# A graph layer over 4096 nodes: x of five of eight groups is loaded transposed, and mean and 1/std are applied elsewhere

## The chip, the core and the metric

The kernel runs on one core of a Trainium2 chip. The metric is the device time of one execution in microseconds. The engines are TensorE (PE: matmuls; its weight loads are listed as PEld), VectorE (DVE), ScalarE (ACT), GpSimd (POOL) and SyncE (SP); SP, ACT and POOL can issue transfers, which run on 16 DMA engines.

## What is computed

x is 4096 x 256, adj is 4096 x 4096 of 0 and 1.

```python
h = jnp.maximum(_layernorm(x, axis=-1), 0.0)          # (x - m) / sqrt(v + eps), no gain
mask = (adj > 0).astype(x.dtype)
deg = jnp.sum(mask, axis=1, keepdims=True)
agg = mask @ h / jnp.maximum(deg, 1.0)
combined = concatenate([h @ W_self + b_self, agg @ W_nb + b_nb], axis=-1)
out = x + relu(combined @ W_comb + b_comb)
```

The kernel folds the weights first, wn = W_nb W_comb[256:] and ws = W_self W_comb[:256]. Then each row of h is needed twice: as z = h wn, which the mask multiplies, and as s = h ws, which is added to the result.

## The kernel before, in words

The 4096 rows of x are 8 groups of 512 (`GROUPS`, `COLS`), a group being four tiles of 128 rows; a group's tile of x is 128 partitions x 1024. The large product mask @ z is done with Strassen's scheme: seven products in place of eight, with sums of mask quadrants (DVE, `a_side`) and of z parts (DVE, `b_side`: four operations; T1 to T4). z is split into a high and a low 16-bit part (ACT `take_high`, then DVE `take_low`, into `ops`).

The output columns are five blocks of widths 256, 512, 512, 512, 256, worked through in 32 units; a unit takes two steps of adj, each 1 MB, loaded by SP into one of `RAWS` = 4 slots of `raw` and turned into 16-bit masks by an ACT sigmoid (`convert`). Block 0 (units 0 to 3) is done while the groups are being prepared (`sum_group`, L780); from unit 4 on PE runs the products of blocks 1 to 4 back to back (`product`, L801).

The change concerns the preparation of the groups. For a group g, before:

- DVE `take_moments` (L459): four bn_stats over the rows of x.
- POOL `normaliser` (L292 to L319): sums, a power of -1/2 (L304), two Newton steps, giving rstd and shift = -mean * rstd per row. (Group 0's is on DVE.)
- ACT `normalise` (L364): four relu(x * rstd + shift), one for each tile of 128 rows, in place.
- PE `transpose_h` (L736): eight 128 x 128 transposes into two PSUM banks; DVE `take_ht` (L492) copies them to `h_t`, of which there are two, used in turn.
- PE `make_z` (L747, 16 matmuls), then, after the transposes of the next group, `make_s` (L756, 2 x 4 matmuls: h_t is the moving operand, so s comes out transposed, with the rows of x along the free axis).
- ACT `take_z` (L373) copies z to `parts`; ACT `take_s` (L383) copies s with the bias added over the x tile `xs`.
- From g = 3 on (`LAG`) PE then does `sum_group(g - 3)`: block 0's seven products with the operands of an earlier group.

Each engine works its list in the order written. PE waits before each `make_s` until `take_z` has emptied the bank it shares. ACT's list for a group is `take_z(g)`, `normalise(g + 2)`, `take_high(g)`, `take_s(g)`, then the conversions in `CONVERSIONS[g]`. DVE's is `b_side(g)`, `take_ht(g + 1)`, `take_moments(g + 4)`, `take_low(g)`, and for some groups an `a_side` (`SUMS`). At the end `add_self` (L609, L612) scales each quarter of a block by 1/deg and adds s, and `finish` applies relu and adds x; SP and POOL store. POOL also sends 1/deg through DRAM to all partitions (`rd_dram`, L345 and L350).

## Time and profile before

| | us |
|---|---|
| median of 3 runs | 282.93 (282.86 to 286.51) |
| the profiled execution | 283.24 |
| its span | 281.5 |

| engine | busy us | share of the span |
|---|---|---|
| PE | 273.7 | 97% |
| DVE | 228.8 | 81% |
| ACT | 179.4 | 64% |
| POOL | 60.9 | 22% |

A row of the profile names engine, line of the kernel, operation, output and input tiles and their shapes, with a count. Matmul ends are modelled, so PE's busy share is not its distance from its peak. DMA-issuing instructions are not counted as busy. The chain is followed back from the last instruction to what released it at each step.

### The profile page before, as it was taken

How to read it: one execution, taken by the hardware profiler on the slowest of the kernel's cores; microseconds unless marked ns; L12 is line 12 of the kernel's file. 1: busy time of each engine (PE TensorE's matmuls, PEld its weight loads, DVE VectorE, ACT ScalarE, POOL GpSimd, SP SyncE). 2: the span in 40 equal slices, each digit the busy share in tenths (PEclk: the TensorE clock that was granted, in tenths of full speed). 3: DMA queues.
4: the chain of work that ended last, by engine and by line, in shares of the span. 5: the costliest groups of instructions: out<-in, count | busy, mean ns of one | idle time of the engine just before them, and what ended most of it. 6: DMA issues, size and time to landing. Idle time of an engine off the chain costs nothing.

```text
span 281.5 us, 4029 instructions
## 1 busy us (share of the span) xinstructions
PE 273.7 (97%) x1508; PEld 167.1 (59%) x1508; DVE 228.8 (81%) x401; ACT 179.4 (64%) x152; POOL 60.9 (22%) x163
## 2 busy tenths in 40 slices
PE   8999797999999999999999999999999999999994
PEld 8877664866866874444444444444444444468883
DVE  3786778778864879689969889998979999699876
ACT  2538977998764865585658656665865566585140
POOL 2478988860000211001011000101000000200000
PEclk9999999999999999999999999999999999999999
DMA  7996044137433499999999999999999999993022
GB/s 250 415 423 259 0 149 151 41 119 289 171 129 149 147 365 321 395 424 428 404 392 360 411 421 405 399 346 415 403 419 421 412 388 375 419 380 154 37 95 96
DMA packets 14404, 82.86 MB, mean 294 GB/s; under 512 B 1776, under 2 KB 2288, under 8 KB 6192
## 3 DMA queue, kind: packets, MB, share of 16 engines
q1 hardware_dynamic: 11808, 73.93, 66.9%
q0 software_dynamic: 2576, 8.67, 7.8%
q8 instruction: 12, 0.20, 0.3%
q14 instruction: 8, 0.07, 0.1%
HBM read 78.38 MB, written 4.21 MB: 293 GB/s over the span
## 4 chain that ended last, share of the span: by engine, by line
PE 79%; POOL 8%; DVE 3%; issue 3%; DMA 3%; ACT 3%; SPq 0%; DVEq 0%
PE bank L801 58%; PE bank L780 9%; PE bank L756 6%; PE bank L747 5%; DMA xs<-x_nat 3%; POOL guess L304 2%; PE bank L736 1%; POOL square_sum L294 1%; DVE w_all L609 1%; ACT xs L364 1%; ACT mask L394 1%; POOL newton_a L308 1%; POOL newton_a L314 1%; POOL newton_b L311 1%; DVE w_all L612 1%
## 5 line engine op out<-in xcount | busy, mean ns | idle before, releaser
L801 PE MATMUL bank<-mask,ops 128*128 128x512 f16 (+1 forms) x896 | 171.1, 352 | 0.0
L394 ACT ACTIVATE mask<-raw,steep_bias 128x2048 f16<-128x2048 int32 x64 | 125.5, 1997 | 45.5 <-PE bank L801 37.0
L801 PEld LDWEIGHTS bank<-mask,ops 128*128 128x128 f16 x896 | 87.4, 98 | 82.1 <-issue 0.6
L527 DVE TENSOR_TENSOR mask<-mask 128x1024 f16<-128x1024 f16 x32 | 22.0, 686 | 14.9 <-ACT mask L394 14.9
L756 PE MATMUL bank<-h_t,w_all 128*128 128x512 f32 x64 | 29.2, 597 | 3.0 <-ACT parts L373 3.0
L780 PE MATMUL bank<-mask,ops 128*128 128x256 f16 x224 | 25.4, 273 | 0.0
L747 PE MATMUL bank<-w_all,h_t 128*128 128x256 f32 x112 | 25.3, 379 | 0.0
L780 PEld LDWEIGHTS bank<-mask,ops 128*128 128x128 f16 x224 | 21.8, 98 | 5.2 <-issue 2.9
L355 POOL DMA_DIRECT2D out<-parts x12 | 6.5, 546 | 85.0 <-DVE parts L622 85.0
L747 PEld LDWEIGHTS bank<-w_all,h_t 128*128 128x128 f32 x112 | 21.0, 190 | 4.0 <-issue 0.7
L532 DVE TENSOR_TENSOR mask<-mask 128x1024 f16<-128x1024 f16 x32 | 22.2, 693 | 1.1
L528 DVE TENSOR_TENSOR mask<-mask 128x1024 f16<-128x1024 f16 x32 | 21.9, 683 | 0.0
L530 DVE TENSOR_TENSOR mask<-mask 128x1024 f16<-128x1024 f16 x32 | 21.9, 683 | 0.0
L364 ACT ACTIVATE xs<-xs,shift,rstd 128x256 f32<-128x256 f32 x32 | 16.6, 592 | 6.1 <-POOL shift L319 6.1
L756 PEld LDWEIGHTS bank<-h_t,w_all 128*128 128x128 f32 x64 | 11.5, 190 | 14.6 <-issue 11.0
L543 DVE TENSOR_TENSOR counts<-counts,counts_pair 128x1024 f16<-128x1024 f16 x27 | 18.7, 692 | 0.9
L539 DVE TENSOR_TENSOR counts_pair<-mask 128x1024 f16<-128x1024 f16 x27 | 18.7, 692 | 0.9
L521 DVE TENSOR_TENSOR ops<-parts,ops 128x1792 f16<-128x1792 f32 x8 | 16.2, 2020 | 3.7 <-ACT ops L379 3.7
L379 ACT CAST ops<-parts 128x1792 f16<-128x1792 f32 x8 | 13.4, 1678 | 5.3 <-DVE parts L516 5.3
L459 DVE BATCH_NORM_STATS2 moments<-xs 128x6 f32<-128x256 f32 x32 | 11.1, 411 | 3.5 <-DMA xs<-x_nat 3.5
L373 ACT COPY parts<-bank 128x512 f32<-128x512 f32 x14 | 7.9, 581 | 6.4 <-PE bank L747 6.4
L383 ACT ACTIVATE xs<-bank,bias 128x512 f32<-128x512 f32 x16 | 10.2, 678 | 2.5 <-PE bank L756 1.7
(113 smaller groups left out, 212.3 us busy)
## 6 DMA issues: line engine op xcount, KB each, us to landing
raw<-adj_t SPq DMA_DIRECT2D x64, 1024.0 KB, 8.0
xs<-x_nat SPq DMA_DIRECT2D x8, 512.0 KB, 10.1
parts<-x_t POOLq DMA_DIRECT2D x3, 1024.0 KB, 8.9
out<-parts POOLq DMA_DIRECT2D x8, 256.0 KB, 6.6
h_t<-rd_dram POOLq DMA_DIRECT2D x3, 512.0 KB, 8.2
out<-parts SPq DMA_DIRECT2D x4, 256.0 KB, 2.1
mask<-w_own SPq DMA_DIRECT2D x1, 515.0 KB, 6.3
mask<-w_near SPq DMA_DIRECT2D x1, 512.0 KB, 4.1
```

Source lines behind the costliest of these rows:

```text
L364: nc.scalar.activation(xs[:, g, k * D:(k + 1) * D], xs[:, g, k * D:(k + 1) * D], ACT.Relu, bias=shift[:, g, k:k + 1], scale=rstd[:, g, k:k ...
L394: nc.scalar.activation(mask[:, u % RING, A11:A22 + 1, s * COLS:(s + 1) * COLS], raw[:, step % RAWS, :].rearrange("p (q n) -> p q n", q=4), ...
L527: nc.vector.tensor_tensor(m[:, S1], m[:, A21], m[:, A22], ALU.add).then_inc(s1_ready, 1)
L528: nc.vector.tensor_tensor(m[:, S3], m[:, A11], m[:, A21], ALU.subtract).then_inc(s3_ready, 1)
L530: nc.vector.tensor_tensor(m[:, S2], m[:, S1], m[:, A11], ALU.subtract).then_inc(s2_ready, 1)
L532: nc.vector.tensor_tensor(m[:, S4], m[:, A12], m[:, S2], ALU.subtract).then_inc(s4_ready, 1)
L539: nc.vector.tensor_tensor(target[:, :, :], m[:, S1:S4 + 1, 0:COLS], m[:, S1:S4 + 1, COLS:2 * COLS], ALU.add).then_inc(pair_counted, 1)
L543: nc.vector.tensor_tensor(counts[:, :, :], counts[:, :, :], counts_pair[:, :, :], ALU.add).then_inc(counted, 1)
L747: last = nc.tensor.matmul(turn_bank(6 * g + 2 + side)[:, s * D:(s + 1) * D], h_t[:, g % 2, c, q * P:(q + 1) * P], w[:, c, :], start=(c == ...
L756: last = nc.tensor.matmul(s_bank(g, half)[:, :], ws[:, c, half * P:(half + 1) * P], h_t[:, g % 2, c, :], start=(c == 0), stop=(c == KC - 1))
L780: last = nc.tensor.matmul(product_out(0, p), ops[:, o, 2 * g + s, part, :], mask[:, u % RING, slot, left:left + HALF], start=(g == 0 and s ...
L801: last = nc.tensor.matmul(product_out(b, p), ops[:, o, t, part, :], mask[:, u % RING, slot, left:left + WIDTHS[b]], start=(t == 0 and part ...
```

## The change

Groups 0 to 2 stay as they were. For groups 3 to 7 (`LATE` = 3):

- SP loads x twice: as rows into `raw` slots 1 to 3 (`x_rows`, for the moments only) and transposed (`x_turned`, prepared by the host) into `xs`. The order of SP's loads changes, and steps 1 to 3 of adj wait until the moments that were read from their slot are taken.
- DVE `means` makes -mean of groups 3 and 4 together (`LATER` = 5), and of 5 to 7 together. ACT `store_means` stores them to `mean_dram`, 4 bytes per piece. POOL `add_mean` issues a DMA that reads the group's 512 means for every partition and adds them to `xs` (`accum_op`).
- ACT `make_h`: one relu over 128 x 1024. The result is the transposed (x - mean) after relu, without 1/std; PE reads it directly, with no transposes and no `take_ht`.
- POOL `late_normaliser` works out 1/std of the five groups in one pass. ACT `take_z` scales z by it, a [128, 1] operand for each tile of rows, in four activations. For s, where rows lie along the free axis, ACT `store_rstd` stores it to `rstd_dram`, POOL `spread_rstd` brings it to all partitions (`rstd_wide`, in `h_t`), and DVE `take_s` multiplies. The bias is no longer added there; `add_self` adds it.
- PSUM banks: z of a late group is in banks 4 and 5, s in 6 and 7; s of group 2 in banks 2 and 3. The waits of `make_z` and `make_s`, the order of ACT's and DVE's lists, `CONVERSIONS` and `SUMS` change with it.

The diff, cut to its core:

```diff
-CONVERSIONS = ((), (0,), (1,), (2,), (3, 4), (5, 6), (7,), (8, 9))
-SUMS = {2: 0, 4: 1, 5: 2}
+LATE = 3
+LATER = 5
+CONVERSIONS = ((), (0,), (1,), (2, 3), (4,), (5,), (6, 7), ())
+SUMS = {2: 0, 4: 1, 6: 2, 7: 3}
...
+        x_rows = [xs[:, g, :] for g in range(LATE)] + [raw_half(1 + (g - LATE) // 2, (g - LATE) % 2)
+                                                       for g in range(LATE, GROUPS)]
+        rstd_wide = h_t[:, :, :, :].rearrange("p r c n -> p (r c) n")
...
+        def z_bank(g, side):
+            return turn_bank(6 * g + 2 + side) if g < LATE else bank[4 + side]
+
         def s_bank(g, half):
-            return bank[half] if g == 0 else turn_bank(6 * g + 6 + half)
+            if g in (0, 2):
+                return bank[g + half]
+            return turn_bank(6 * g + 6 + half) if g < LATE else bank[6 + half]
+
+        def h_of(g):
+            return h_t[:, g % 2] if g < LATE else xs[:, g, :].rearrange("p (c n) -> p c n", c=KC)
+
+        def rstd_slot(g):
+            return (g - LATE + 2) % 4
...
             def load_x(g):
-                sp.dma_start(xs[:, g, :], x_nat[g]).then_inc(x_landed[g], 16)
+                sp.dma_start(x_rows[g], x_nat[g]).then_inc(x_landed[g], 16)
+
+            def load_turned(g):
+                sp.dma_start(xs[:, g, :], x_turned[g - LATE]).then_inc(turned_landed[g], 16)
...
             load_x(0)
             sp.dma_start(near, w_near).then_inc(near_landed, 16)
             sp.dma_start(own_w, w_own).then_inc(own_landed, 16)
-            for g in range(1, 4):
+            for g in range(1, 6):
                 load_x(g)
+            load_turned(3)
             load_raw(0)
-            load_x(4)
+            load_x(6)
+            load_x(7)
+            load_turned(4)
+            sp.wait_ge(moments_ready, 5)
             load_raw(1)
-            load_x(5)
+            load_turned(5)
+            sp.wait_ge(moments_ready, 7)
             load_raw(2)
-            load_x(6)
+            load_turned(6)
+            sp.wait_ge(moments_ready, 8)
             load_raw(3)
-            load_x(7)
+            load_turned(7)
             for step in range(RAWS, 2 * UNITS):
                 load_raw(step)
             for b in (BLOCKS - 2, BLOCKS - 1):
...
+            def late_normaliser():
+                pool.wait_ge(moments_ready, GROUPS)
+                late = slice(LATE, GROUPS)
+                m = moments[:, late]
+                nc.gpsimd.tensor_tensor(late_a[:, late], m[:, :, :, 1], m[:, :, :, 4], ALU.subtract)
+                nc.gpsimd.tensor_tensor(late_b[:, late], m[:, :, :, 2], m[:, :, :, 5], ALU.add).then_inc(late_sums_ready, 1)
+                pool.wait_ge(late_sums_ready, 1)
+                nc.gpsimd.tensor_scalar(late_var[:, late], late_b[:, late], 1.0 / D, EPS, ALU.mult, ALU.add)
...
+                nc.gpsimd.tensor_tensor(late_var[:, late], late_a[:, late], late_var[:, late],
+                                        ALU.add).then_inc(late_var_ready, 1)
+                pool.wait_ge(late_var_ready, 1)
+                pool.wait_ge(late_half_ready, 1)
+                nc.gpsimd.tensor_tensor(late_guess[:, late], late_var[:, late], late_half[:, late],
+                                        ALU.pow).then_inc(late_guess_ready, 1)
+                pool.wait_ge(late_guess_ready, 1)
+                for i in range(2):
+                    target = (late_guess, rstd)[i]
...
+                    nc.gpsimd.tensor_tensor(target[:, late], late_a[:, late], late_guess[:, late],
+                                            ALU.mult).then_inc(late_rstd_ready, 1)
+                    pool.wait_ge(late_rstd_ready, i + 1)
+
+            def add_mean(g):
+                pool.wait_ge(turned_landed[g], 16)
+                pool.dma_start(xs[:, g, :].rearrange("p (c n) -> p c n", c=KC),
+                               mean_dram[g:g + 1].rearrange("(p o) n -> p o n", o=1).broadcast_to([P, KC, COLS]),
+                               accum_op=ALU.add).then_inc(mean_added[g], 16)
+
+            def spread_rstd(i, first_g, n):
+                slot = rstd_slot(first_g)
+                pool.dma_start(rstd_wide[:, slot:slot + n, :],
+                               rstd_dram[first_g:first_g + n].rearrange("(o g) n -> o g n", o=1)
+                               .broadcast_to([P, n, COLS])).then_inc(rstd_landed[i], 16)
...
-            for g in range(1, GROUPS):
+            for g in range(1, LATE):
                 normaliser(g)
+            pool.wait_ge(mean_stored[0], 16)
+            add_mean(3)
+            add_mean(4)
+            late_normaliser()
+            pool.wait_ge(mean_stored[1], 16)
+            add_mean(5)
+            pool.wait_ge(rstd_stored, 16)
+            pool.wait_ge(s_in_psum, 4)
+            spread_rstd(0, 3, 2)
+            add_mean(6)
+            add_mean(7)
+            pool.wait_ge(s_in_psum, 6)
+            spread_rstd(1, 5, 2)
+            pool.wait_ge(s_ready, 8)
+            spread_rstd(2, 7, 1)
 
             pool.wait_ge(low_ready, GROUPS)
             pool.dma_start(x_out(0), x_t[:, :, :, x_cols(0)]).then_inc(xt_landed, 16)
-            pool.wait_ge(s_in_psum, 2 * GROUPS)
+            pool.wait_ge(s_ready, 2 * GROUPS)
             pool.dma_start(x_last, x_t[:, :, :, x_cols(BLOCKS - 1)]).then_inc(xt_last_landed, 16)
...
             def take_z(g):
+                if g >= LATE:
+                    act.wait_ge(late_rstd_ready, 2)
                 for side in range(2):
                     o = B21 if side else B11
                     act.wait_ge(z_in_psum, 2 * g + side + 1)
                     if g >= 2 and side == 0:
                         act.wait_ge(low_ready, g - 1)
-                    nc.scalar.copy(parts[:, g % 2, o:o + 2, :, :],
-                                   turn_bank(6 * g + 2 + side)[:, :].rearrange("p (s h n) -> p h s n", s=2, h=2)
-                                   ).then_inc(z_ready, 1)
+                    if g < LATE:
+                        nc.scalar.copy(parts[:, g % 2, o:o + 2, :, :],
+                                       z_bank(g, side)[:, :].rearrange("p (s h n) -> p h s n", s=2, h=2)
+                                       ).then_inc(z_ready, 1)
+                    else:
+                        for s in range(2):
+                            q = 2 * side + s
+                            last = nc.scalar.activation(parts[:, g % 2, o:o + 2, s, :],
+                                                        z_bank(g, side)[:, s * D:(s + 1) * D]
+                                                        .rearrange("p (h n) -> p h n", h=2), ACT.Identity,
+                                                        bias=zero_col[:, 0:1], scale=rstd[:, g, q:q + 1])
+                        last.then_inc(z_ready, 1)
+
+            def make_h(g):
+                act.wait_ge(mean_added[g], 16)
+                nc.scalar.activation(xs[:, g, :], xs[:, g, :], ACT.Relu, bias=zero_col[:, 0:1]).then_inc(late_h_ready, 1)
+
+            def store_means(i, first_g, end_g):
+                act.wait_ge(mean_ready, i + 1)
+                act.dma_start(mean_dram[first_g:end_g].rearrange("g (q p) -> p g q", p=P),
+                              late_mean[:, first_g:end_g, :], allow_slow_non_contiguous=True).then_inc(mean_stored[i], 16)
+
+            def store_rstd():
+                act.wait_ge(late_rstd_ready, 2)
+                act.dma_start(rstd_dram[LATE:GROUPS].rearrange("g (q p) -> p g q", p=P),
+                              rstd[:, LATE:GROUPS, :], allow_slow_non_contiguous=True).then_inc(rstd_stored, 16)
...
-                nc.scalar.activation(xs[:, g, half * COLS:(half + 1) * COLS], s_bank(g, half)[:, :],
-                                     ACT.Identity, bias=bias[:, half:half + 1]).then_inc(s_ready, 1)
+                nc.scalar.copy(xs[:, g, half * COLS:(half + 1) * COLS], s_bank(g, half)[:, :]).then_inc(s_ready, 1)
...
             normalise(1)
-            act.wait_ge(cols_ready, 2)
             take_s(0, 0)
             take_s(0, 1)
             normalise(2)
+            act.wait_ge(zero_ready, 1)
+            store_means(0, LATE, LATER)
             take_z(1)
             take_high(0)
-            for g in range(1, GROUPS):
-                if g > 1:
-                    take_z(g)
-                if g + 2 < GROUPS:
-                    normalise(g + 2)
-                take_high(g)
-                take_s(g, 0)
-                take_s(g, 1)
+            take_s(1, 0)
+            take_s(1, 1)
+            convert(0)
+            store_means(1, LATER, GROUPS)
+            make_h(3)
+            for g in range(2, GROUPS):
+                take_z(g)
+                take_high(g - 1)
                 for step in CONVERSIONS[g]:
                     convert(step)
+                if g < LATE:
+                    take_s(g, 0)
+                    take_s(g, 1)
+                    store_rstd()
+                if g + 2 < GROUPS:
+                    make_h(g + 2)
+            take_high(GROUPS - 1)
+            convert(8)
+            convert(9)
...
+            def means(i, first_g, end_g):
+                dve.wait_ge(moments_ready, end_g)
+                g = slice(first_g, end_g)
+                nc.vector.tensor_tensor(late_sum[:, g], moments[:, g, :, 1], moments[:, g, :, 4],
+                                        ALU.add).then_inc(late_summed, 1)
+                dve.wait_ge(late_summed, i + 1)
+                nc.vector.tensor_scalar(late_mean[:, g], late_sum[:, g], -0.5, None, ALU.mult).then_inc(mean_ready, 1)
+
+            def take_s(g):
+                dve.wait_ge(rstd_landed[(g - LATE) // 2], 16)
+                dve.wait_ge(s_in_psum, 2 * g + 2)
+                for half in range(2):
+                    nc.vector.tensor_tensor(xs[:, g, half * COLS:(half + 1) * COLS], s_bank(g, half)[:, :],
+                                            rstd_wide[:, rstd_slot(g), :], ALU.mult).then_inc(s_ready, 1)
...
-                nc.vector.tensor_tensor(wide(c), wide(c), own(b, side, half), ALU.add).then_inc(pre_ready, 1)
+                nc.vector.scalar_tensor_tensor(out=wide(c), in0=own(b, side, half), scalar=bias[:, half:half + 1],
+                                               in1=wide(c), op0=ALU.add, op1=ALU.add).then_inc(pre_ready, 1)
...
+            means(0, LATE, LATER)
+            take_moments(5)
             take_ht(2)
             b_side(1)
+            take_moments(6)
+            take_moments(7)
+            means(1, LATER, GROUPS)
             take_low(0)
-            take_moments(5)
-            take_low(1)
             for g in range(2, GROUPS):
                 b_side(g)
-                if g + 1 < GROUPS:
-                    take_ht(g + 1)
-                else:
-                    a_side(3)
-                if g + 4 < GROUPS:
-                    take_moments(g + 4)
-                take_low(g)
+                take_low(g - 1)
                 if g in SUMS:
                     a_side(SUMS[g])
+                if g >= LATE:
+                    take_s(g)
+            take_low(GROUPS - 1)
...
-                    pe.wait_ge(ht_ready, side + 1 if g == 0 else 2 * g + 2)
+                    if g < LATE:
+                        pe.wait_ge(ht_ready, side + 1 if g == 0 else 2 * g + 2)
+                    else:
+                        pe.wait_ge(late_h_ready, g - LATE + 1)
+                    if g == LATE:
+                        pe.wait_ge(s_ready, 2 + side + 1)
+                    elif g > LATE:
+                        pe.wait_ge(z_ready, 2 * (g - 1) + side + 1)
                     for s in range(2):
                         q = 2 * side + s
                         for c in range(KC):
-                            last = nc.tensor.matmul(turn_bank(6 * g + 2 + side)[:, s * D:(s + 1) * D],
-                                                    h_t[:, g % 2, c, q * P:(q + 1) * P], w[:, c, :],
+                            last = nc.tensor.matmul(z_bank(g, side)[:, s * D:(s + 1) * D],
+                                                    h_of(g)[:, c, q * P:(q + 1) * P], w[:, c, :],
                                                     start=(c == 0), stop=(c == KC - 1))
                     last.then_inc(z_in_psum, 1)
 
             def make_s(g, half):
-                if g > 0:
+                if g == 1:
                     pe.wait_ge(z_ready, 2 * g + half + 1)
+                elif g == 2:
+                    pe.wait_ge(cols_ready, 2)
+                elif g == LATE:
+                    pe.wait_ge(z_ready, 2 * (g - 1) + half + 1)
+                elif g > LATE:
+                    pe.wait_ge(s_ready, 2 * (g - 1) + half + 1)
                 for c in range(KC):
                     last = nc.tensor.matmul(s_bank(g, half)[:, :], ws[:, c, half * P:(half + 1) * P],
-                                            h_t[:, g % 2, c, :], start=(c == 0), stop=(c == KC - 1))
+                                            h_of(g)[:, c, :], start=(c == 0), stop=(c == KC - 1))
...
                 if g == 0:
-                    pe.wait_ge(cols_ready, 2)
-                    pe.wait_ge(s_ready, 2)
+                    pe.wait_ge(s_ready, 6)
...
                 make_z(g)
-                if g + 1 < GROUPS:
+                if g + 1 < LATE:
                     transpose_h(g + 1)
                 make_s(g, 0)
                 make_s(g, 1)
...
     x_nat = x.reshape(2, GROUPS, 2, P, D).transpose(1, 3, 2, 0, 4).reshape(GROUPS, P, 4 * D)
+    x_turned = x.reshape(2, GROUPS, D, KC, P).transpose(1, 4, 3, 0, 2).reshape(GROUPS, P, 4 * D)[LATE:]
+    x_late = x.reshape(2, GROUPS, 2, P, D).transpose(1, 3, 0, 2, 4).reshape(GROUPS, P, 4 * D)
+    x_nat = np.concatenate([x_nat[:LATE], x_late[LATE:]], axis=0)
```

## Rows read from the trace of the kernel before

**Rows 1.** The chain that ended last, in order of time: start us, us, what.

```profile
24.02 1.05 POOL guess L304
...
27.54 0.26 POOL shift L319
...
37.21 0.21 POOL shift L319
...
51.42 3.46 PE bank L747 x16
...
54.88 0.87 PE bank L736 x8
...
55.75 3.44 PE bank L756 x8
...
59.19 3.06 PE bank L780 x28
...
103.30 42.30 PE bank L801 x196
```

**Rows 2.** Busy time by stretch; after the engines the granted clock, DMA share and GB/s.

```profile
25.00:35.00 10.00, 8.61 (x40) 5.99 (x38) 8.02 (x12) 9.34 (x12) 8.71 (x21) 1.00 0.06 25
...
45.00:50.00 5.00, 5.00 (x25) 2.86 (x24) 4.86 (x10) 2.89 (x6) 4.61 (x9) 1.00 0.58 213
...
104.00:268.00 164.00, 164.00 (x882) 83.19 (x881) 144.09 (x230) 103.62 (x58) 13.44 (x22) 1.00 0.93 371
```

**Rows 3.** Timeline of PE: start us, us, engine, line, operation, count [idle before, releaser].

```profile
29.12 3.62 PE L747 MATMUL bank<-w_all,h_t 128*128 128x256 f32 x16
...
35.05 3.70 PE L756 MATMUL bank<-h_t,w_all 128*128 128x512 f32 x8 [1.44 <-ACT parts L373]
...
44.66 3.70 PE L756 MATMUL bank<-h_t,w_all 128*128 128x512 f32 x8 [1.58 <-ACT parts L373]
```

**Rows 4.** Timeline of ACT, same columns, from 22 to 35 us.

```profile
22.20 2.07 ACT L364 ACTIVATE xs<-xs,shift,rstd 128x256 f32<-128x256 f32 x4
...
25.01 0.59 ACT L373 COPY parts<-bank 128x512 f32<-128x512 f32 x1 [0.27 <-PE bank L747]
...
25.49 1.69 ACT L379 CAST ops<-parts 128x1792 f16<-128x1792 f32 x1
...
31.39 1.25 ACT L383 ACTIVATE xs<-bank,bias 128x512 f32<-128x512 f32 x2
...
32.54 1.99 ACT L394 ACTIVATE mask<-raw,steep_bias 128x2048 f16<-128x2048 int32 x1
```

**Rows 5.** Timeline of DVE, same columns, up to 63 us.

```profile
14.59 0.67 DVE L503 TENSOR_TENSOR parts<-bank,mask 128x512 f32<-128x512 f32 x1
...
20.61 2.70 DVE L459 BATCH_NORM_STATS2 moments<-xs 128x6 f32<-128x256 f32 x8
...
26.65 0.42 DVE L511 TENSOR_TENSOR parts<-parts 128x256 f32<-128x256 f32 x1
...
28.15 2.01 DVE L521 TENSOR_TENSOR ops<-parts,ops 128x1792 f16<-128x1792 f32 x1
...
62.13 0.69 DVE L527 TENSOR_TENSOR mask<-mask 128x1024 f16<-128x1024 f16 x1 [1.02 <-ACT mask L394]
```

**Rows 6.** DMA issues: line, queue, count, KB each, median us from issue to landing.

```profile
h_t<-rd_dram POOLq DMA_DIRECT2D x3, 512.0 KB, 8.2
...
mask<-w_near SPq DMA_DIRECT2D x1, 512.0 KB, 4.1
...
h_t<-x_t POOLq DMA_DIRECT2D x1, 512.0 KB, 12.5
...
out<-h_t SPq DMA_DIRECT2D x4, 128.0 KB, 1.7
...
rd_dram<-rdeg POOLq DMA_DIRECT2D x3, 4.0 KB, 6.1
...
rd_dram<-rdeg POOLq DMA_DIRECT2D x1, 2.0 KB, 9.0
```

More of the change, by code:

```diff
@@ L96, in gnn_kernel @@
         shift = sb("shift", [P, GROUPS, 4], F32)
+        late_sum = sb("late_sum", [P, GROUPS, 4], F32)
+        late_mean = sb("late_mean", [P, GROUPS, 4], F32)
+        late_a = sb("late_a", [P, GROUPS, 4], F32)
+        late_b = sb("late_b", [P, GROUPS, 4], F32)
+        late_var = sb("late_var", [P, GROUPS, 4], F32)
+        late_guess = sb("late_guess", [P, GROUPS, 4], F32)
+        late_half = sb("late_half", [P, GROUPS, 4], F32)
         steep_bias = sb("steep_bias", [P, 1], F32)
@@ L458, in take_moments @@
                 for k in range(4):
-                    last = nc.vector.bn_stats(moments[:, g, k, :], xs[:, g, k * D:(k + 1) * D])
+                    last = nc.vector.bn_stats(moments[:, g, k, :], x_rows[g][:, k * D:(k + 1) * D])
                 last.then_inc(moments_ready, 1)
```

39 lines of the change are left out of this document (38 added, 1 removed).

## The prediction

> **What bounds the kernel now.** I read the chain of work that ended last first, because the shares alone say only that TensorE (PE) is busy. From the start of block 1's products at 103.30 us the chain is PE and little else, and the stage table gives PE 164.00 of 164 us there [rows 1, 2]. What starts that stretch earlier shortens the run by as much; nothing in it gives a late start back. So the whole question is when 103.30 us moves.
>
> Before it, PE work is unbroken from s of group 3 at 44.66 us on: z of a group 3.46, its transposes 0.87, s 3.44, one group's first products 3.06 [rows 1]. Ahead of that the chain is POOL's normaliser: 9.7 us from the shift of group 3 to that of group 4 (27.54 to 37.21). There PE does have holes: it waits 1.44 us before s of group 2 and 1.58 before s of group 3, both for ScalarE's `take_z`, which stands in ScalarE's queue behind other work [rows 3]. These holes and the transposes are all that the change can win.
>
> **What it removes.** Five transposes (groups 3 to 7) of 0.87 are 4.35 us of PE, at most 7.4 us with the two holes. s of group 2 gets banks 2 and 3, so it follows z of group 2 at once: 29.12 + 3.46 + 3.44 = 36.0 us [rows 1, 3]. ScalarE trades four scaled relus (2.07) and its two `take_s` (1.25) per late group for one plain relu of 1024 columns; between 0.63 for 512 columns (half of 1.25) and 1.99 for 2048 I take 1.1. Its `take_z` grows from two copies of 0.59 to four scaled activations, priced as the four of `normalise`, 2.07 [rows 4]. VectorE drops `take_ht` and gains two multiplies out of PSUM of 0.67 [rows 5]. Per group no engine is nearer to its limit than before; these edits cost nothing while DVE and ScalarE keep up with a PE round of 3.46 + 3.44 + 3.06 = 9.96.
>
> **What it adds: four transfers in a row on the way to s of group 4.** [...] So in place of POOL's arithmetic there are: `store_means(0)` (call its time M, issue to landing), the accumulating `add_mean(3)` (A), then `store_rstd` (S) and `spread_rstd(0)` (R). PE's order is fixed: z(3) waits for `make_h(3)`, s(4) waits for DVE's `take_s(3)`, and sum, z and s of all later groups are queued behind s(4).
>
> Followed through the queues: ScalarE ends `normalise(2)` at 22.20 + 2.07 = 24.3, when the means of groups 3 and 4 are there (their moments end at 20.61 + 2.70 = 23.3, and two small operations follow), and issues the store [rows 4, 5]. A lands at 24.3 + M + A. ScalarE stands at `make_h(3)` meanwhile, with `take_z(2)` and the conversions behind it, which nobody needs sooner. Then `make_h(3)` 1.1, `take_z(2)` 1.2, `take_high(1)` 1.7, one conversion 2.0, `take_s(2)` 1.25: 7.2 [rows 4], and only now `store_rstd`, S and R, and half of `take_s(3)` at 0.67 [rows 5]. So s(4) begins at 24.3 + 7.2 + 0.7 = 32.2 + (M + A + S + R).
>
> From s(4) to block 1 the old trace takes 103.30 - 44.66 = 58.64, less s(3) 3.70, sum 3.06, z(4) 3.46 and the transposes of groups 5 to 7, 2.6: 45.8 us [rows 1, 3]. One more wait: at group 7 DVE must do b_side (four of 0.42 with gaps, 1.6), `take_low` 2.0, `a_side` (six of 0.69) 4.1 and half a `take_s` 0.67 after a `take_z` of 2.07, in all 10.4, against PE's 9.96: 0.4 us [rows 4, 5]. Then block 1 begins at 78.4 + (M + A + S + R), and it breaks even with 103.30 at a sum of 24.9 us, 6.2 per transfer.
>
> **The price of a transfer.** No accumulating transfer and none of 4-byte pieces is in the trace, so I go by the nearest. Small stores to DRAM (`rd_dram<-rdeg`, 4 KB) take 6.1 us to land, one 9.0; the small end is 1.7 for a 128 KB store at the end of the run. A broadcast of 512 KB out of DRAM (`h_t<-rd_dram`) takes 8.2; the ends are 4.1 for 512 KB early and 12.5 for the slowest 512 KB [rows 6]. The medians come from a stretch in which DMA is 0.93 busy; around 45 to 50 us it was 0.58 [rows 2]. That argues for less than the medians for S and R; that M has 1,024 pieces of 4 bytes, S 2,560, and A also reads its target argues for more. The two pull against each other and I take the medians: M = S = 6.1, A = R = 8.2, sum 28.6.
>
> The Trainium skill, "DMA: Bandwidth & Descriptors", section Rules for kernel authors, speaks against the change here: a last dimension that is not contiguous is lowered to one descriptor per element. By it S would be dearer than any row shown, and no run here shows by how much.
>
> **The sum.** A lands at 38.6, z(3) starts at 39.7 (PE idle 3.7 us from 36.0), z(4) ends at 39.7 + 3.46 + 3.44 + 3.06 + 3.46 = 53.1, s(4) starts at 60.8 (idle 7.7). Block 1 begins at 107.0, 3.7 us later than 103.30. The add in `add_self` now takes the bias in the same instruction; I count nothing for it, though its last four uses, after the products, have no cover. The profiled execution took 283.24 us (its span 281.5): with 3.7 more 286.9. The median of the runs shown, 282.93, lies 0.3 lower: 286.6. In words: the gain of some 7 us on PE is real, and two new holes of 11 us take its place.
>
> Not on the path by these rows: POOL's `late_normaliser` starts once the last moments are taken, about 31.5 (two groups at 2.70 from 28.15 on, where `take_low(0)` stood, and the means) [rows 5]; with the dearest old normaliser, the 9.7, it ends at 41.2, before `store_rstd` at 45.8.
>
> **Rivals.** Within 2% of 282.93 means 277.3 to 288.6, about what a measurement of this kernel can tell from no change; in terms of M + A + S + R that is 19.3 to 30.6.
> - Long transfers (slower, 0.24). 4-byte pieces or the read of the target make the four sum to over 30.6. With both stores at 9.0 it is 34.4 and 292.4 us; with A and R at 12.5 too, 43.0 and 301.0. For it: pieces far smaller than any in the trace, and that x6, x7, four raw steps and turned x of groups 5 to 7 load meanwhile. Against it: from 25 to 35 us DMA was 0.06 busy before, so there is room [rows 2].
> - The clock (slower, 0.14). The trace shows the granted clock at 1.00 in every stretch listed, the 2.4 GHz level, with waits of PE of at most 1.6 us around there [rows 2, 3]; the new holes are 3.7 and 7.7 us. At the 1.2 GHz level z(3) and s(4) would take twice 3.46 and 3.44: 290.1 us for one of them, 293.5 for both. The Trainium skill, "TensorE: Matmul & The Clock Gate", section HAM oscillation, says that idle gaps bring the clock down; no run here shows it yet.
> - Short transfers (faster, 0.12). In a free DMA system the rows' lower ends are M = S = 1.7 and A = R = 4.1. Then s(4) follows z(4) with no wait, z(3) starts at 36.0, and block 1 at 36.0 + 13.4 + 45.8 + 0.4 = 95.6: 7.7 us sooner, 275.2 us. It needs a sum under 19, every transfer at well under its median.
> - 1/std is late, not the mean (same, 0.05). One power of 4 columns takes 1.05 us where the other POOL operations take about 0.2 [rows 1]; if the 0.85 above that grows with the columns, 20 of them add 3.4, and `late_normaliser` ends at 44.6. Then short M and A buy next to nothing: s(4) cannot start before 44.6 + S + R + 0.7 = 59.6 with the medians, and the run takes 285.4.
>
> The forecast, 286.6 us, has 0.45, its own range 279 to 288.6. Faster by over 2%: 0.12; within: 0.45 + 0.05 = 0.50; slower: 0.24 + 0.14 = 0.38. The range is 278 to 297: it leaves out some 0.08 below and 0.10 above.
>
> **What would show it.** In the new profile: no transposes after group 2 (5 x 8 fewer); PE idle before z of group 3 until `make_h`, itself released by the accumulating DMA at 37 to 41 us; PE idle before s of group 4, released by DVE's `take_s`, that by the DMA of `rstd_wide`; small stores at 5 to 9 us; block 1's first products at 105 to 109. I am wrong if PE is idle for less than 3 us before s(4), if ScalarE waits for late_rstd at `store_rstd`, or if the products of block 1 themselves slow down.

## The result and the profile after

The changed kernel takes 316.38 us (median of 4 runs, 316.31 to 317.32), the kernel before 282.91 us: 1.117 times as long, interval 1.112 to 1.122. The profiled execution took 317.32 us, its span 315.5. The forecast was 286.6, its range 278 to 297. Ratios here and below leave out executions that took over 1.5% longer than the fastest of the same kernel.

The chain of work that ended last, answering [rows 1] (start us, us, what):

```profile
23.39 14.75 DMA mean_dram<-late_mean
38.45 12.07 DMA xs<-mean_dram
50.76 24.97 DMA rstd_dram<-rstd
76.02 12.41 DMA h_t<-rstd_dram
89.20 5.75 PE bank L938 x8
...
98.01 3.46 PE bank L923 x16
101.46 3.43 PE bank L938 x8
...
137.31 42.30 PE bank L982 x196
```

The four transfers named in the prediction are on the chain, in the order named, with nothing of another engine between them longer than 0.8 us. They take 14.75 + 12.07 + 24.97 + 12.41 = 64.2 us where 28.6 were expected. Block 1 starts at 137.31 instead of 103.30, 34.0 later, and the span is 34.0 longer: as expected, the stretch from block 1 on neither gives nor takes.

PE's order of work around the two holes, answering [rows 3] (start us, us, engine, line, operation, output and inputs, shapes, count; in brackets the idle time before and its releaser):

```profile
28.70 3.62 PE L923 MATMUL bank<-w_all,h_t 128*128 128x256 f32 x16
32.15 3.60 PE L938 MATMUL bank<-h_t,w_all 128*128 128x512 f32 x8
51.74 5.71 PE L923 MATMUL bank<-w_all,xs 128*128 128x256 f32 x16 [16.00 <-ACT xs L509]
57.29 3.60 PE L938 MATMUL bank<-xs,w_all 128*128 128x512 f32 x8
60.73 3.22 PE L961 MATMUL bank<-mask,ops 128*128 128x256 f16 x28
63.78 3.62 PE L923 MATMUL bank<-w_all,xs 128*128 128x256 f32 x16
89.20 5.75 PE L938 MATMUL bank<-xs,w_all 128*128 128x512 f32 x8 [21.80 <-DVE xs L654]
```

s(2) follows z(2) without a wait and ends at 35.75 (36.0 expected): the old holes of 1.44 and 1.58 us are gone. The new ones are 16.0 us before z(3) and 21.8 us before s(4), where 3.7 and 7.7 were expected. Behind each hole the first matmuls take 5.7 us, against 3.46 and 3.43 in the groups after them.

Busy time by stretch, answering [rows 2] (behind the engines the granted clock, the DMA engines' share and GB/s):

```profile
26.00:29.00 3.00, 3.00 (x9) 1.42 (x8) 2.97 (x9) 1.45 (x3) 0.00 (x0) 1.00 0.99 332
29.00:32.00 3.00, 3.00 (x16) 2.64 (x15) 2.93 (x8) 2.38 (x2) 0.00 (x0) 1.00 1.24 22
32.00:35.00 3.00, 3.00 (x9) 1.46 (x8) 0.74 (x1) 0.00 (x0) 0.00 (x0) 1.00 0.33 35
35.00:38.00 3.00, 0.75 (x2) 0.00 (x0) 0.00 (x0) 0.00 (x0) 0.00 (x0) 1.00 0.51 25
41.00:44.00 3.00, 0.00 (x0) 0.00 (x0) 0.00 (x0) 0.00 (x0) 2.48 (x8) 0.50 1.03 393
...
70.00:90.00 20.00, 0.80 (x1) 0.50 (x2) 1.29 (x2) 2.59 (x5) 3.63 (x4) 0.50 0.94 228
...
104.00:268.00 164.00, 164.00 (x858) 85.59 (x857) 143.28 (x227) 109.93 (x67) 13.06 (x21) 1.00 0.91 352
```

Two things are to be seen. The granted clock is 0.50, the 1.2 GHz level, inside both holes. And from 29 to 38 us, while the first two small stores are under way, all DMA engines together move 22 to 35 GB/s, although SP has issued five loads of 512 KB and more between 29.1 and 31.6 us; once the first store has landed (38.1) the rate goes to 393 GB/s. Not all of a store's time is like this: from 26 to 29 us the first store is under way too, and 332 GB/s move. The packet records of the trace divide it: the DMA engines take up the store's 1,024 pieces between 27.4 and 29.0 us, and the slow stretch is what follows until it lands.

The issues of the small stores, answering [rows 6] (queue, form, count, size, median us from issue to landing):

```profile
mean_dram<-late_mean ACTq DMA_DIRECT2D x1, 4.0 KB, 14.8
mean_dram<-late_mean ACTq DMA_DIRECT2D x1, 6.0 KB, 36.8
rstd_dram<-rstd ACTq DMA_DIRECT2D x1, 10.0 KB, 25.0
```

ScalarE around the third store, answering [rows 4] (columns as for PE):

```profile
50.54 1.15 ACT L509 ACTIVATE xs<-xs,zero_col 128x1024 f32<-128x1024 f32 x1 [19.16 <-DMA xs<-mean_dram]
50.76 0.37 ACTq L518 DMA_DIRECT2D rstd_dram<-rstd  x1
51.60 1.05 ACT L495 COPY parts<-bank 128x512 f32<-128x512 f32 x2
52.54 1.70 ACT L523 CAST ops<-parts 128x1792 f16<-128x1792 f32 x1
54.12 2.01 ACT L537 ACTIVATE mask<-raw,steep_bias 128x2048 f16<-128x2048 int32 x1
56.03 1.07 ACT L527 COPY xs<-bank 128x512 f32<-128x512 f32 x2
```

`store_rstd` stands behind all of these in ScalarE's list, yet it is issued 0.2 us after `make_h(3)` begins, 6 us before `take_s(2)` is done. 1/std had been ready since 49.07 us.

### The profile page after: what moved, and what is told of

It reads as the page before. It is cut to its first block, busy times and chain, and to the rows that moved or that the text cites. A ratio compares the mean times of both kernels' runs of the same rounds, so it can differ in the third digit from the quotient of the medians.

```text
span 315.5 us, 3894 instructions
## 1 busy us (share of the span) xinstructions
PE 272.6 (86%) x1468; PEld 163.8 (52%) x1468; DVE 230.2 (73%) x405; ACT 172.8 (55%) x137; POOL 41.7 (13%) x97
## 3 DMA queue, kind: packets, MB, share of 16 engines
q10 hardware_dynamic: 5168, 0.02, 3.9%
## 4 chain that ended last, share of the span: by engine, by line
PE 67%; DMA 21%; DVE 4%; POOL 3%; issue 2%; ACT 1%; DVEq 0%; POOLq 0%
PE bank L982 52%; DMA rstd_dram<-rstd 8%; PE bank L961 7%; PE bank L938 5%; DMA mean_dram<-late_mean 5%; DMA h_t<-rstd_dram 4%; DMA xs<-mean_dram 4%; PE bank L923 3%; DMA xs<-x_nat 1%; DVE moments L612 1%; POOL guess L359 1%; DVE w_all L780 1%; DVE w_all L777 1%; PE bank L1013 1%; ACT xs L483 1%
## 5 line engine op out<-in xcount | busy, mean ns | idle before, releaser
L938 PE MATMUL bank<-xs,w_all 128*128 128x512 f32 x40 | 20.1, 651 | 21.8 <-DVE xs L654 21.8
L923 PE MATMUL bank<-w_all,xs 128*128 128x256 f32 x80 | 20.2, 410 | 16.0 <-ACT xs L509 16.0
L509 ACT ACTIVATE xs<-xs,zero_col 128x1024 f32<-128x1024 f32 x5 | 5.7, 1146 | 41.1 <-DMA xs<-mean_dram 41.1
L679 DVE TENSOR_TENSOR parts<-parts 128x256 f32<-128x256 f32 x8 | 3.4, 424 | 33.9 <-ACT parts L495 19.9
L923 PEld LDWEIGHTS bank<-w_all,xs 128*128 128x128 f32 x80 | 16.2, 209 | 19.2 <-ACT xs L509 16.8
L961 PEld LDWEIGHTS bank<-mask,ops 128*128 128x128 f16 x224 | 21.8, 98 | 5.3 <-issue 2.9
L938 PEld LDWEIGHTS bank<-xs,w_all 128*128 128x128 f32 x40 | 8.3, 211 | 30.8 <-DVE xs L654 22.2
L654 DVE TENSOR_TENSOR xs<-bank,h_t 128x512 f32<-128x512 f32 x10 | 6.4, 682 | 21.8 <-DMA h_t<-rstd_dram 21.8
L501 ACT ACTIVATE parts<-bank,zero_col,rstd 128x256 f32<-128x256 f32 x20 | 9.9, 558 | 11.5 <-PE bank L923 11.5
```

Source lines behind the costliest of these rows:

```text
L923: last = nc.tensor.matmul(z_bank(g, side)[:, s * D:(s + 1) * D], h_of(g)[:, c, q * P:(q + 1) * P], w[:, c, :], start=(c == 0), stop=(c == ...
L938: last = nc.tensor.matmul(s_bank(g, half)[:, :], ws[:, c, half * P:(half + 1) * P], h_of(g)[:, c, :], start=(c == 0), stop=(c == KC - 1))
L961: last = nc.tensor.matmul(product_out(0, p), ops[:, o, 2 * g + s, part, :], mask[:, u % RING, slot, left:left + HALF], start=(g == 0 and s ...
```

## The experiments

The theory after the result: the stores are long because they consist of 4-byte pieces (1,024, 1,536 and 2,560 of them). Rivals: the accumulation in the transfer is what costs; the loads on SP's queue are what costs; the clock. Beside the single runs stood runs of the kernel before on the same chips: 283.13 to 283.29 us.

**Contiguous stores (e1).** The same bytes in 128 pieces, one per partition, for all three stores. Mean and 1/std reach other columns than they belong to.

```diff
-  act.dma_start(mean_dram[first_g:end_g].rearrange("g (q p) -> p g q", p=P),
-                late_mean[:, first_g:end_g, :], allow_slow_non_contiguous=True)
+  act.dma_start(mean_dram[first_g:end_g].rearrange("g c -> (g c)").rearrange("(p n) -> p n", p=P),
+                late_mean[:, first_g:end_g, :].rearrange("p g q -> p (g q)"))
```

> The kernel after, with the three small stores (means twice, 1/std) written as one contiguous run of 32 to 80 bytes per partition in place of 4-byte pieces: 128 pieces per store instead of 1,024, 1,536 and 2,560. Bytes and waits are the same; the values land in another order in DRAM, so mean and 1/std reach the wrong columns. Theory pieces (the store's time is the number of its pieces): the first mean store falls from 14.8 to 3 to 6 us, the 1/std store from 25.0 to 3 to 7, the loads of adj issued beside them are no longer held up, the accumulating DMA falls from 12 to about 9; the run takes 281 to 290 us. Rival traffic (a small store waits its turn behind the loads, whatever its pieces): both stores stay above 10 us and the run above 300. Rival round trip (any small store to DRAM and its semaphore are slow here): the same, both stores stay where they are within 3 us.

Measured 284.87 us. The DMA section of each page counts the packets of a queue; q10 carries the three small stores (changed kernel, then e1):

```profile
q10 hardware_dynamic: 5168, 0.02, 3.9%
q10 hardware_dynamic: 432, 0.02, 0.1%
```

That is 5,120 pieces and 48 packets more in the first, 3 x 128 and 48 in the second. The chain of e1, and below it one stretch (columns as above):

```profile
23.40 5.75 DMA mean_dram<-late_mean
29.46 13.25 DMA xs<-mean_dram
43.93 5.19 PE bank L923 x16
49.12 3.43 PE bank L938 x8
...
104.86 42.30 PE bank L982 x196
```

```profile
32.00:35.00 3.00, 3.00 (x9) 1.46 (x8) 0.81 (x1) 0.00 (x0) 2.48 (x8) 1.00 1.00 386
```

One edit gives back 31.5 of the 33.5 us. The stores take 5.75, 9.0 and 5.5 us, the first and the third near the 6.1 of the prediction; the fourth transfer and the wait before s(4) have left the chain. From 32 to 35 us the loads move 386 GB/s, against 35 in the changed kernel. The accumulating DMA does not get shorter (13.25, where about 9 was expected). So the form of the stores is the cause of nearly all of the loss; what is left is PE's wait of 8.2 us before z(3), behind M and A, and z(3) at the low clock (5.19 us; see e6).

**No accumulation (e2).** The DMA copies the means over the turned x, where it added them.

```diff
   mean_dram[g:g + 1].rearrange("(p o) n -> p o n", o=1).broadcast_to([P, KC, COLS])
-  accum_op=ALU.add
```

> The kernel after, with the five mean DMAs as plain copies of the same broadcast rows (no accumulation, so h is made of -mean alone); bytes written and waits are the same, the read of the target and the addition are left out. Theory (accumulating costs little by itself, its 12 to 19 us are a matter of what the small stores do to the DMA engines): the first of the five lands in 10 to 12 us and the run stays at 310 to 316. Rival (the addition is what makes it slow): it falls to about 8 us like the other broadcast, the later ones from 16 to 19 us to about 8, and the run is 4 to 10 us shorter than 316.4.

Measured 308.51 us, 8 us less than the changed kernel, but not by A alone: M 13.07, A 10.40, S 20.81, R 9.87. All four are somewhat shorter, S most; the sum is still 54.2. M comes before the edit can act, so its 1.7 us less are scatter between executions (13.26 in e7, whose edit comes later too); how much of the rest is scatter isn't shown. Neither the theory (310 to 316) nor its rival (A at about 8) was met.

**Contiguous stores and plain copies (e4).** Both edits together: e1's three stores, and in `add_mean`

```diff
-                               accum_op=ALU.add).then_inc(mean_added[g], 16)
+                               ).then_inc(mean_added[g], 16)
```

> The kernel after with contiguous stores as in e1_long_pieces and with plain copies in place of the accumulating DMAs (the read of the target and the addition are left out, and mean and 1/std reach other columns). Theory (the accumulating DMA is slow because of the loads beside it, the addition is a small part): its first use lands in 9 to 12 us against 13.3, time 281 to 284. Rival (addition is most of it): 5 to 7 us, time 277 to 280.

Measured 282.98 us, the time of the kernel before. A is 10.76 us against 13.25 with the addition in e1: the addition costs 2.5 us of A, beside the same loads. Even so z(3) waits 5.7 us and runs at the low clock (5.28).

**Loads held back (e3).** SP waits for the first mean store before `load_raw(1)`, and so before everything behind it.

```diff
             sp.wait_ge(moments_ready, 5)
+            sp.wait_ge(mean_stored[0], 16)
             load_raw(1)
```

> The kernel after, with the loads of adj steps 1 to 3 and of turned x of groups 5 to 7 held back on SP until the first mean store has landed, so that this store has the DMA engines to itself. Theory pieces: 1,024 pieces still take 8 to 13 us (14.8 before), the stretch shows DMA busy at a few GB/s. Rival traffic: the store lands within 5 us. The accumulating DMA then meets 4.5 MB of loads, so the run's time may go either way, 310 to 325.

Measured 316.95 us. By stretch (clock, DMA share and GB/s at the end):

```profile
23.70:32.00 8.30, 8.30 (x36) 5.87 (x35) 7.78 (x21) 6.29 (x7) 0.00 (x0) 1.00 0.06 1
26.00:29.00 3.00, 3.00 (x8) 1.33 (x7) 2.97 (x9) 1.68 (x2) 0.00 (x0) 1.00 0.00 0
29.00:32.00 3.00, 3.00 (x15) 2.63 (x14) 2.93 (x9) 2.49 (x2) 0.00 (x0) 1.00 0.00 0
32.00:35.00 3.00, 3.00 (x9) 1.55 (x9) 1.08 (x1) 0.00 (x0) 2.68 (x4) 1.00 0.50 10
38.00:41.00 3.00, 0.00 (x0) 0.00 (x0) 0.00 (x0) 0.00 (x0) 2.84 (x3) 0.60 0.88 33
```

With the DMA engines otherwise empty (share 0.06, 1 GB/s) M takes 8.29 us, from 23.72 to 32.01, so 1,024 pieces cost that by themselves, and the remaining 6.5 of the 14.75 come from the loads beside it (4.8 and 5.0 by the M of e2 and e7). The DMA engines are not busy with the pieces for so long: by the packet records they take them up between 24.7 and 25.3 us, and from 26 to 32 us their share is 0.00. The time lies between the last piece that they take up and the landing. But the delay only moves: the loads start at 32.1, beside the second mean store, and crawl at 10 to 82 GB/s until that lands at about 44 us; A, queued among them, takes 21.92. The price of the small stores is paid by whatever runs beside them.

**Another queue (e5).** POOL issues the mean stores in place of ScalarE.

```diff
+            def store_means(i, first_g, end_g):
+                pool.wait_ge(mean_ready, i + 1)
+                pool.dma_start(mean_dram[first_g:end_g].rearrange("g (q p) -> p g q", p=P),
...
+            store_means(0, LATE, LATER)
             pool.wait_ge(mean_stored[0], 16)
```

> The kernel after with its 4-byte pieces, but with both mean stores issued by POOL instead of ACT; the 1/std store stays on ACT. In the kernel after, SP's loads issued at 29 to 32 us hardly move until the mean store has landed at 38 us (25 to 37 GB/s). Theory (loads of SP that are issued behind ACT's store wait for it, in the path that the two share): with the store on POOL the loads of 29 to 38 us run at over 150 GB/s. Rival (the small writes fill the DMA engines): still under 60 GB/s until the store has landed, whoever issues it. The first mean store takes 8 to 20 us in either case; time 300 to 325.

Measured 316.44 us: no change. M is 12.64, the second 17.3, and the loads are as slow as before:

```profile
32.00:35.00 3.00, 3.00 (x10) 1.62 (x9) 1.15 (x1) 0.00 (x0) 0.00 (x0) 1.00 0.18 35
35.00:38.00 3.00, 1.15 (x3) 0.19 (x1) 0.00 (x0) 0.00 (x0) 1.03 (x2) 1.00 0.51 30
```

So it isn't something that ScalarE's and SP's queues share: small writes hold the loads up whoever issues them. What does it, between the pieces' being taken up and the landing, stays open.

**Only the 1/std store contiguous (e7).** The second half of e1's diff alone.

> The kernel after with only the 1/std store contiguous (its values land in another order); the mean stores keep their 4-byte pieces. Theory (the four transfers add up on one path): 1/std store 5 to 8 us instead of 25.0, s of group 4 follows z of group 4 within 3 us, the hole before z of group 3 stays (14.8 and 12 us for mean store and accumulation); time 291 to 297. Rival (the second mean store of 1,536 pieces, issued first, holds the 1/std store up): the 1/std store stays above 15 us and the time above 304.

Measured 301.42 us, where the theory expected 291 to 297. S takes 10.1 us now and lands at 59.8 (columns as above):

```profile
49.69 0.34 ACTq L518 DMA_DIRECT2D rstd_dram<-rstd  x1
59.95 1.28 POOL L414 DMA_DIRECT2D xs<-mean_dram  x1 [12.12 <-PE bank L938]
60.80 1.05 POOL L420 DMA_DIRECT2D h_t<-rstd_dram  x1
```

Line 414 at 59.95 is `add_mean(5)`, which waits for the second mean store: issued at 31.08, it took 28.4 us, until 59.5. (The row names PE as its releaser; PE had long been done.) `spread_rstd(0)` stands behind it in POOL's list and goes out at 60.80. As S itself lands only 0.3 us after the second mean store, this order costs at most 1.0 us here. The rest of the miss is S at 10.1 us, whose pieces move only from 53.7 on, when the last of the second mean store's do, R at 10.86, and s(4), which starts at 72.43, 6.2 us after z(4), and takes 6.63 us at the low clock. The rival (S above 15 us) wasn't met either. In the changed kernel the second mean store lands earlier (30.9 + 36.8 = 67.7) than S (75.7), and so the order in POOL's list can't be seen there. Why that store takes 36.8 us, the packet records of the changed kernel tell: from 44 to 54 us the engines take up 419 of its pieces beside 392 packets of SP's queue and 418 of POOL's. So beside other transfers the engines take up 4-byte pieces and the far larger packets of the other queues in about equal numbers.

**The clock (e6).** e1 with 34 matmuls of no use in PE's hole before z(3).

```diff
                 if g == LATE:
+                    pe.wait_ge(s_ready, 2)
+                    for _ in range(34):
+                        nc.tensor.matmul(bank[0][:, 0:P], ones[:], ones[:], start=True, stop=True)
```

> e1_long_pieces with 34 matmuls of 128 columns on constants put before z of group 3, some 7 us of work for PE in its hole of 8 us. Theory (the half clock that follows the hole costs what z of group 3 loses, 5.19 against 3.46 us): granted clock 1.00 throughout, z of group 3 takes 3.46, time 283.0 to 283.4 against 284.9. Rival (the slow z is no matter of the clock): it still takes over 5 us and the time stays at 284.9.

Measured 285.35 us, no gain on e1's 284.87, though the mean granted clock is 0.999 (0.987 in e1) and z(3) takes 3.72 instead of 5.19 us. PE's and ScalarE's rows say where it went:

```profile
44.52 3.72 PE L923 MATMUL bank<-w_all,xs 128*128 128x256 f32 x16 [0.71 <-ACT xs L509]
...
69.24 3.70 PE L938 MATMUL bank<-xs,w_all 128*128 128x512 f32 x8 [1.10 <-DVE xs L654]
```

```profile
43.32 1.15 ACT L509 ACTIVATE xs<-xs,zero_col 128x1024 f32<-128x1024 f32 x1 [11.46 <-DMA xs<-mean_dram]
...
57.97 1.18 ACT L509 ACTIVATE xs<-xs,zero_col 128x1024 f32<-128x1024 f32 x1
59.01 1.96 ACT L501 ACTIVATE parts<-bank,zero_col,rstd 128x256 f32<-128x256 f32 x4
```

From `make_h(3)` on ScalarE has 17.7 us of work without a gap before it ends `take_z(4)`; DVE's b_side, `take_low(4)`, an `a_side` and `take_s(4)` follow, and s(5) needs the last. That line ends 25.9 us after A has landed (43.30 to 69.24; A landed 0.6 us earlier in e1), whatever PE does. In e1 it ended at 68.6 with s(5) at 69.01, so there were 0.4 us to be had by a faster z(3), not 1.7.

**Versions that compute the whole result.** Four attempts to keep the gain and lose the price.

v1: the columns of a late group stand in the order 4p + q, so that a partition's four means are 16 contiguous bytes; `make_z` reads its stationary operand with a step of four.

```diff
-  mean_dram[first_g:end_g].rearrange("g (q p) -> p g q", p=P)
+  mean_dram[first_g:end_g].rearrange("g (p q) -> p g q", q=4)
-  h_of(g)[:, c, q * P:(q + 1) * P]
+  h_of(g)[:, c, :].rearrange("m (p q) -> m q p", q=4)[:, q, :]
```

> A kernel that computes the same as before with longer pieces: the host orders the columns of turned x so that column 4p+q belongs to row p of tile q; the stores of mean and 1/std then write 16 bytes in one piece per group and partition (256, 384 and 640 pieces); z takes its stationary operand with a step of four columns, and VectorE reads s out of PSUM with that step. Theory pieces: first mean store 5 to 7 us, 1/std store 5 to 9 us, no wait before s of group 4, time 284 to 288 us as with the contiguous stores (284.9), if the stepped operands cost nothing. Rival (stepped operands are slow): z of a late group above 3.46 us, or the multiplies of s above 0.70 us, and 2 to 10 us more. Rival traffic: stores above 10 us, 300 or more.

v2: v1, and SP holds its later loads until the first mean is added.

```diff
             sp.wait_ge(moments_ready, 7)
+            sp.wait_ge(mean_added[3], 16)
             load_raw(2)
```

> v1_order, with SP holding adj steps 2 and 3 and turned x of groups 6 and 7 back until the accumulating DMA of group 3 has landed. With the pieces longer, the largest term left is that DMA, 13.3 us in the run with contiguous stores, beside 3 MB of loads. Theory (it waits its turn among the loads): it lands in 6 to 9 us, PE's hole before z of group 3 shrinks from 8 to 2 to 5 us, s of group 4 then waits 0 to 4 us for 1/std; time 278.5 to 283. Rival (the accumulation itself takes that long): it stays above 11 us and the time within 1.5 us of v1_order, or longer because the loads come late.

v3: v2, and 1/std is worked out and stored in two passes.

```diff
-            def late_normaliser():
-                pool.wait_ge(moments_ready, GROUPS)
-                late = slice(LATE, GROUPS)
+            def late_normaliser(k):
+                first_g, end_g = ((LATE, LATER), (LATER, GROUPS))[k]
+                pool.wait_ge(moments_ready, end_g)
+                late = slice(first_g, end_g)
```

> v2_hold, with POOL's 1/std made in two passes, groups 3 and 4 as soon as their moments are there (before the accumulating DMAs are issued) and groups 5 to 7 after them, and stored in two pieces accordingly; the 1/std of groups 3 and 4 is then stored while SP holds its loads back. Theory (in v2_hold the 17.0 us of the 1/std store beside 400 GB/s of loads is all that is left): the first 1/std store lands in 3 to 6 us, s of group 4 no longer waits, block 1 starts at 99 to 101 us and the run takes 279 to 281.5. Rival (the held loads come too late for the conversions, or the clock drops anyway): 283 or more, with PE waiting for a conversion.

v4: columns in the order of the change; mean and 1/std are turned by a small transpose on PE, copied out of PSUM and stored as 8 or 12 rows of 512 bytes; loads held and passes split as in v3.

```diff
+                nc.tensor.transpose(flat_psum(i), (late_mean if i < 2 else rstd)[:, first_g:end_g, :].rearrange("p g q -> p (g q)"),
+                                    ident[:]).then_inc(flat_in_psum, 1)
...
+                act.dma_start((mean_dram if i < 2 else rstd_dram)[first_g:end_g].rearrange("g (q p) -> (g q) p", p=P),
+                              flat[0:flat_rows(i), i, :])
```

> The kernel after with its column order, but the small matrices of mean and 1/std are turned on TensorE (a transpose of 128 x 8 or 128 x 12 each), copied to SBUF and stored as 8 or 12 rows of 512 bytes; the loads are held and 1/std is split as in v3_split. Theory pieces: each store lands in 2.5 to 5 us, z costs 3.46 again instead of 3.84 with the stepped operand; time 276 to 280, 1 to 2.5% faster than the kernel before. Rival (a store to DRAM has a floor near 5 us here): as v3_split less the 1.9 us of the stepped operand, 277 to 280, with the accumulating DMA landing no sooner than in v3_split.

| kernel | us (profiled run) | ratio to before, interval | M | A | S | R | block 1 at |
|---|---|---|---|---|---|---|---|
| changed | 316.38 (317.32) | 1.117 (1.112 to 1.122) | 14.75 | 12.07 | 24.97 | 12.41 | 137.31 |
| v1 | 287.53 (289.21) | 1.015 (1.013 to 1.017) | 5.66 | 13.29 | 6.3 | | 108.53 |
| v2 | 300.14 (296.51) | 1.052 (1.046 to 1.057) | 5.66 | 6.6 | 17.04 | 4.0 | 116.52 |
| v3 | 287.23 (286.97) | 1.014 (1.006 to 1.022) | 6.0 | | 7.55 | | 106.17 |
| v4 | 284.26 (285.79) | 1.004 (1.002 to 1.006) | 4.08 | | | | 105.80 |

Where a cell is empty the transfer is not on the chain. v2 to v4 were expected to beat the kernel before; none of the four did. The larger pieces bring M to 4.1 to 6.0 us each time; the small stores after it took 4.4 to 17.0. v1 pays for its order in `make_z` (3.84 us against 3.46, five times). In v2 holding the loads halves A (6.6), so that POOL's `late_normaliser` (until 44.4 us) takes A's place on the chain: the prediction's rival of a late 1/std. The released loads then run beside S, whose 640 pieces of 16 bytes take 17.04 us (6.3 in v1). In v3 and v4 both are mended, and group 5 is late instead. v4's chain:

```profile
40.80 15.93 DMA xs<-mean_dram
...
56.75 0.04 ACT xs L522
...
57.80 1.92 ACT parts L514 x4
...
67.24 0.69 DVE xs L666
...
67.98 5.40 PE bank L971 x8
```

The accumulating DMA of group 5 runs among the released loads for 15.93 us; `make_h(5)` waits for it, `take_z(4)` stands behind that in ScalarE's list, and DVE's operands and `take_s(4)` behind that, so s(5) starts 3.84 us late, at half clock (5.40 us against 3.43). With 1.99 before z(3) and 1.36 before s(4) that makes 9.2 us lost, and block 1 starts 2.5 later than before: some 6.7 us were won, near the 7.4 that the prediction gave as the most there is.

## Why the prediction was wrong

Its steps against the trace, in us; the times of start are sums of the rows above them:

| step | predicted | measured | difference |
|---|---|---|---|
| M issued | 24.3 | 23.39 | -0.9 |
| M | 6.1 | 14.75 | +8.7 |
| A | 8.2 | 12.07 | +3.9 |
| ScalarE's work ahead of `store_rstd` | 7.2 | 0.24 | -7.0 |
| S | 6.1 | 24.97 | +18.9 |
| R | 8.2 | 12.41 | +4.2 |
| gaps between issues, half a `take_s` | 0.7 | 1.4 | +0.7 |
| s(4) starts | 60.8 | 89.20 | +28.4 |
| from s(4) to block 1 | 46.2 | 48.11 | +1.9 |
| block 1 starts | 107.0 | 137.31 | +30.3 |

**The step that failed is the price of a transfer.** The four transfers, their order and the path through them were right; their prices were not. Nor was the break-even: all but the four transfers comes to 137.31 - 64.2 = 73.1 us, so it lay at a sum of 30.2 instead of 24.9, for ScalarE's 7.2 us below. The prediction took `rd_dram<-rdeg`, a store of 4 KB, as the nearest row [rows 6], since it matched in size. It did not match in the pieces, and the time went by those: 1,024 pieces of 4 bytes took 8.3 us with nothing beside them (8.1 ns each) and 12.6 to 14.8 beside loads, 1,536 pieces 13.1 to 36.8, 2,560 pieces 20.8 to 25.5; 128 pieces of the same bytes 5.4 to 10.1. In all runs the smaller pieces were also the more numerous ones (4 bytes with 1,024 and more, 16 with 256 to 640, 32 to 80 with 128, 512 with 8 or 12), so no run separates their number from their size. S had 2.5 times the pieces of M and the same price in the sum. The argument for less (DMA nearly idle around 30 us [rows 2]) was set against the argument for more as if the two were of one size. The upper bounds of the rival of long transfers failed in the same way: 9.0 for S was the slowest small store seen, 43.0 the largest sum, and the range ended at 297.

The Trainium skill, "DMA: Bandwidth & Descriptors", section Rules for kernel authors, has a last dimension that isn't contiguous lowered to one descriptor per element. The traces agree with it: 5,168 packets in q10 against 432 in e1, and S at 24.97 us for 10 KB in single elements, 5.5 us contiguous. The prediction named the rule and kept 6.1 us for S.

**Also of that rival, but not sized:** the loads as neighbours. The prediction named them as a reason for long transfers; they work both ways. They cost M 4.8 to 6.5 us (e3) and A most of its excess: 13.25 us beside loads in e1, 6.6 without them in v2. In turn the small stores, once taken up, hold the loads at 22 to 35 GB/s, which nothing in the trace of before showed. The read of the target, the reason named for A, was with the addition worth 2.5 us (e4).

**ScalarE's 7.2 us** was a wrong reading of the queue: a DMA issue goes out while compute instructions ahead of it still wait for the engine. The waits of its list do hold it: 1/std was ready at 49.07 us, and `store_rstd` went at 50.76, once A had landed (50.52) and `make_h(3)` was let go. The first mean store did the same, at 23.39, before `normalise(2)` ended at 23.83. So that each engine works its list in the order written, as said above, isn't so for a DMA issue and the compute instructions before it. By luck these 7.0 us made the miss smaller; without them the forecast would have been nearer 280 and further off.

**The clock** was a rival at 0.14, and both its conditions came true: z(3) and s(4) ran at half clock. They lost 2.25 and 2.3 us by it, where 3.46 and 3.44 were priced. It decided nothing: only s(4)'s 2.3 lie on the chain, and in e1's form of the kernel z(3)'s share is hidden behind ScalarE and DVE but for 0.4 us (e6). The wait of 0.4 us at group 7 did not come.

**A wait not named** is that of `spread_rstd(0)` behind `add_mean(5)`, and so behind the second mean store, in POOL's list. It cost nothing in the changed kernel and at most 1.0 us in e7. The prediction followed ScalarE's and PE's lists past the new waits and POOL's only for its arithmetic.

**Right:** the wins on PE (1508 matmuls to 1468, both old holes gone), no cost in `add_self` (from the end of the products to the end of the span 13.3 us before and after), and the rest of the run unchanged. 1/std was not on the path either, but with little to spare: `late_normaliser` stands behind the wait for M in POOL's list, began at 40.2 us instead of 31.5, and was done at 49.1, before A (50.5). In v2, with a shorter A, it was on the path.

## What to carry to other kernels

Price a small transfer by its pieces and not by its bytes, and look for the row with pieces of the same number and size; if there is none, leave the upper end open rather than close it with the slowest row seen. A transfer in the way of the bound pays for its neighbours and its neighbours pay for it: moving one out of another's way mostly moves the wait to the next (v2, v3, v4). When a stretch is held by several engines in turn, what one of them saves (e6) comes back only up to the slack of the next.

## What the runs showed of the hardware

- Stores of 4-byte pieces took 8.1 ns per piece with nothing beside them (1,024 in 8.29 us, e3), 8 to 24 beside other transfers (2,560 in 20.8, 1,536 in 36.8).
- The DMA engines were done with the 1,024 pieces by 25.3 us, the store landed at 32.0 (e3). While a store of this kind was past that point and not yet landed, all transfers together moved 22 to 35 GB/s (changed kernel, 29 to 38 us; 180 to 386 in e1 at that time). Which queue issued the store made no difference (12.6 to 14.8 us either way).
- A DMA issue in ScalarE's list overtakes the compute instructions ahead of it, but not their waits: out at 50.76 us, the last of them done at 57.1, the last wait over at 50.5.
- The first accumulating DMA of a run, 512 KB, took 6.6 us with the loads held back (v2) and 12 to 22 us beside them; a plain one 10.4 to 10.8 beside them.
- A power of 20 columns on POOL took 3.56 us, of 4 columns 1.05 [rows 1], once 2.8 in the trace of before.
- A stationary operand read with a step of four elements makes 16 matmuls take 3.84 us instead of 3.46.
